# Expert rows added by the scattering DMA into two DRAM arrays

## The edit

`pair_rows` with its 16384 rows becomes two arrays `sums0` and `sums1` of 4096 rows, which are cleared by four DMAs of 2 MB during the attention part. The scatter now adds to a token's row; even blocks go to `sums0`, odd ones to `sums1`. Before it issues a scatter, GpSimd waits until the scatter two blocks earlier, the last one into the same array, has landed. VectorE no longer works out which choice a row is, and the tail loads two rows a token, with one addition.

```diff
-        pair_rows = dram("pair_rows", [N * TOPK, D])
+        sums = [dram(f"sums{i}", [N, D]) for i in range(SUMS)]      # SUMS = 2
...
+            def clear_sums(k, half):
+                at = half * N // 2
+                sp.dma_start(sums[k][at:at + N // 2, :].rearrange("(t p) d -> p t d", p=P),
+                             no_row[:, 0:D].unsqueeze(1).to_broadcast([P, NT // 2, D])).then_inc(s["sums_in"], 16)
+            over_tiles(sp, keep, {TB: lambda: clear_sums(0, 0), TB + 1: lambda: clear_sums(0, 1), TB + 2: lambda: clear_sums(1, 0),
+                                  TB + 3: lambda: clear_sums(1, 1), NT + 1: first_groups})
...
             def load_pairs(n, t):
-                ge(sp, s["y_half_d"], n - 3)
-                sp.dma_start(pr[:, t, :, :].rearrange("p k d -> p (k d)"), pairs_of[ds(P * n, P), :]).then_inc(pr_in[t], 16)
+                ge(sp, s["y_sum_d"], n - 3)
+                for k in range(SUMS):
+                    sp.dma_start(pr[:, t, k, :], sums[k][ds(P * n, P), :]).then_inc(pr_in[t], 16)
...
                 q = (r - 4) % SLOTS
-                ge_all(gp, (s["yb_d"], b4 + 1), (s["dest_d"], b4 + 1))
-                gp.indirect_dma_start(pair_rows, bass.IndirectOffsetOnAxis(ap=dest[:, q, :], axis=0), yb[:, q % 4, :], None,
-                                      bounds_check=N * TOPK - 1, oob_is_err=False).then_inc(yb_sent[q % 4], 16)
+                before = (q - SUMS) % 4
+                ge_all(gp, (s["yb_d"], b4 + 1), (s["dest_d"], b4 + 1), (yb_sent[before], 4 * (b4 - SUMS - before) + 16))
+                gp.indirect_dma_start(sums[q % SUMS], bass.IndirectOffsetOnAxis(ap=dest[:, q, :], axis=0), yb[:, q % 4, :], None,
+                                      bounds_check=N - 1, oob_is_err=False, compute_op=ALU.add).then_inc(yb_sent[q % 4], 16)
+            gp.wait_ge(s["sums_in"], 16 * 2 * SUMS)
...
-                    dve.scalar_tensor_tensor(out=is_e[:, :], in0=xb[:, r, EXPERT:EXPERT + TOPK], scalar=eb,
-                                             in1=choice_no[:, :], op0=ALU.is_equal, op1=ALU.mult,
-                                             accum_out=nth_choice[:, r % 2, :]).then_inc(s["nthc_d"], 1)
...
-                    dve.tensor_tensor(dest[:, r, :], nth_choice[:, r % 2, :], xb[:, r, META:META + 1], ALU.add).then_inc(s["dest_d"], 1)
+                    dve.tensor_copy(dest[:, r, :], xb[:, r, META:META + 1]).then_inc(s["dest_d"], 1)
...
-                    dve.tensor_tensor(y_half[:, t % 2, :, :], pr[:, t, 0:2, :], pr[:, t, 2:4, :], ALU.add).then_inc(s["y_half_d"], 1)
...
-                    dve.tensor_tensor(y_sum[:, t, :], y_half[:, t % 2, 0, :], y_half[:, t % 2, 1, :], ALU.add)\
-                        .then_inc(s["y_sum_d"], 1)
+                    dve.tensor_tensor(y_sum[:, t, :], pr[:, t, 0, :], pr[:, t, 1, :], ALU.add).then_inc(s["y_sum_d"], 1)
```

More of the change, by code:

```diff
@@ L45 @@
 NOWHERE = 1 << 20
+SUMS = 2
 WHOLE = float(1 << 23)
@@ L218, in adaln_kernel @@
         region_of = sb("region_of", [P, E])
-        choice_no = sb("choice_no", [P, TOPK])
         block_no = sb("block_no", [P, 2])
@@ L281, in adaln_kernel @@
         act_bT = view(4, P); yb = view(4, D)
-        is_e = sb("is_e", [P, TOPK]); is_e_w = sb("is_e_w", [P, TOPK]); nth_choice = sb("nth_choice", [P, 2, 1])
+        is_e_w = sb("is_e_w", [P, TOPK])
         wt = sb("wt", [P, SLOTS, 1]); dest = sb("dest", [P, SLOTS, 1], I32)
@@ L292, in weights_view @@
             return next_part(w13_area, w13_end, dims)
-        pr = weights_view(4, TOPK, D); y_half = weights_view(2, 2, D); y_sum = weights_view(4, D); y_gated = weights_view(2, D)
+        pr = weights_view(4, SUMS, D); y_sum = weights_view(4, D); y_gated = weights_view(2, D)
         out_t = weights_view(4, D)
@@ L299, in adaln_kernel @@
         flat = ps[:, :, :].rearrange("p b n -> p (b n)")
-        names = """c_in wmod_first_in wmod_in w_in wo_in wg_in shared_in experts_in tails_in nobody_in const_a const_done
+        names = """c_in wmod_first_in wmod_in w_in wo_in wg_in shared_in experts_in tails_in nobody_in const_a const_done sums_in
             tanh_done silu_twice silu_done wide_done modcol_mm modcol_done row_mods_mm gate_steps modrow_done
@@ L312, in adaln_kernel @@
             g_mm u_mm gate_s_d act_s_d z_mm ws2_gated_d x2_d
-            xbT_mm xbT_d up_mm gate_d actb_d actT_mm actT_d down_mm yb_d wt_d nthc_d dest_d
-            y_half_d y_sum_d y_gated_d out_d""".split()
+            xbT_mm xbT_d up_mm gate_d actb_d actT_mm actT_d down_mm yb_d wt_d dest_d
+            y_sum_d y_gated_d out_d""".split()
         s = {n: sem(n) for n in names}
@@ L327, in adaln_kernel @@
         out_rows = out.rearrange("b s d -> (b s) d")
-        pairs_of = pair_rows.rearrange("(t k) d -> t (k d)", k=TOPK)
         x_parts = (0, 2, 12, 22, NT)
@@ L424, in first_groups @@
                 load_group(1, 1)
-            over_tiles(sp, keep, {NT + 1: first_groups})
+            def clear_sums(k, half):
[4 more added lines that the diff above has]
+                                  TB + 3: lambda: clear_sums(1, 1), NT + 1: first_groups})
             for g in range(2, EARLY):
@@ L496, in _ @@
             gp.iota(region_of[:, :], [[REGION, E]], base=0, channel_multiplier=0, allow_small_or_imprecise_dtypes=True)
-            gp.iota(choice_no[:, :], [[1, TOPK]], base=0, channel_multiplier=0, allow_small_or_imprecise_dtypes=True)
             gp.iota(block_no[:, :], [[P, 2]], base=0, channel_multiplier=1, allow_small_or_imprecise_dtypes=True)
-            gp.iota(token4[:, :], [[0, 1]], base=0, channel_multiplier=TOPK, allow_small_or_imprecise_dtypes=True)
+            gp.iota(token4[:, :], [[0, 1]], base=0, channel_multiplier=1, allow_small_or_imprecise_dtypes=True)
             gp.wait_ge(s["const_a"], made)
@@ L1100, in step @@
                     ge(dve, s["meta_d"], t4.n + 1)
-                    dve.tensor_scalar(token4[:, :], token4[:, :], float(TOPK * P), None, ALU.add).then_inc(s["token_d"], 1)
+                    dve.tensor_scalar(token4[:, :], token4[:, :], float(P), None, ALU.add).then_inc(s["token_d"], 1)
                     ge(dve, s["weight_d"], t4.n + 1)
@@ L1209, in expert_step @@
                                              accum_out=wt[:, r, :]).then_inc(s["wt_d"], 1)
-                    ge(dve, s["nthc_d"], b0 + 1)
                     ge(dve, s["wt_d"], b0 + 1)
-                    dve.tensor_tensor(dest[:, r, :], nth_choice[:, r % 2, :], xb[:, r, META:META + 1], ALU.add).then_inc(s["dest_d"], 1)
+                    dve.tensor_copy(dest[:, r, :], xb[:, r, META:META + 1]).then_inc(s["dest_d"], 1)
                 if b3 is not None:
@@ L1228, in sums_of_choices @@
                 for t in (2 * pair, 2 * pair + 1):
-                    dve.wait_ge(pr_in[t], 16 * (k + 1))
-                    ge(dve, s["y_sum_d"], 4 * k + t - 1)
-                    dve.tensor_tensor(y_half[:, t % 2, :, :], pr[:, t, 0:2, :], pr[:, t, 2:4, :], ALU.add).then_inc(s["y_half_d"], 1)
-                for t in (2 * pair, 2 * pair + 1):
                     n = 4 * k + t
-                    dve.wait_ge(s["y_half_d"], n + 1)
+                    dve.wait_ge(pr_in[t], 16 * SUMS * (k + 1))
                     ge(dve, s["y_gated_d"], n - 3)
-                    dve.tensor_tensor(y_sum[:, t, :], y_half[:, t % 2, 0, :], y_half[:, t % 2, 1, :], ALU.add)\
-                        .then_inc(s["y_sum_d"], 1)
+                    dve.tensor_tensor(y_sum[:, t, :], pr[:, t, 0, :], pr[:, t, 1, :], ALU.add).then_inc(s["y_sum_d"], 1)
             for k in range(GROUPS):
```

## What the kernel has to compute

```python
scores = softmax(xf @ Wg)                      # T = 4096 tokens, E = 32
weights, indices = top_k(scores, 4)
y = zeros_like(xf)
for e in range(E):
    # tok, w: the tokens of expert e and their weights
    out = swiglu(xf[tok], W1[e], W2[e], W3[e]) * w[:, None]
    y = y.at[tok].add(out)
z = swiglu(xf, Ws1, Ws2, Ws3)                  # shared expert
return x + gb * (y + z)
```

## The kernel as it stood

| what | value |
|---|---|
| the profiled execution's own time | 775.32 us |
| its span in the trace | 773.7 us |
| PE / DVE / ACT / POOL busy over the span | 88% / 73% / 50% / 51% |
| PE busy from 480 to 600 us (expert loop) | 120.00 of 120.00 us, granted clock 1.00 |
| DMA share from 480 to 600 us | 0.51, 157 GB/s |
| DMA share from 688 to 745 us (tail, PE busy 52.83 us) | 0.91, 308 GB/s |
| DMA share from 745 to 774 us (tail, PE busy 8.79 us) | 0.58, 192 GB/s |
| traffic by slices of 19.3 us, from 619 us on | 162, 159, 119, 134, 322, 301, 290, 147 GB/s |

### Profiler output for the unedited kernel

One profiled execution on the slowest core, in us unless ns is written; L12 is line 12 of the kernel. 1 busy time (PEld: TensorE's weight loads), 2 busy tenths in 40 slices (PEclk: granted clock), 3 DMA queues, 4 the chain that ended last, 5 costly groups with the idle time before them and its releaser, 6 DMA issues.

```text
span 773.7 us, 19254 instructions
## 1 busy us (share of the span) xinstructions
PE 677.7 (88%) x4501; PEld 499.2 (65%) x4502; DVE 561.6 (73%) x2557; ACT 388.5 (50%) x1014; POOL 394.9 (51%) x467
## 2 busy tenths in 40 slices
PE   6788898888888889888795999999999999979990
PEld 5356566555566556565453888888888888835550
DVE  2887899999999999999563566656565556527774
ACT  1354456555455555555322666666666666620100
POOL 3014355444654455544561566666666566547665
PEclk9997999999999999999897999999999999998996
DMA  9996111111211111111365554555555455339984
GB/s 292 309 302 217 51 71 64 64 57 65 73 61 66 55 71 71 57 64 65 127 208 169 151 161 153 155 158 155 159 155 159 143 162 159 119 134 322 301 290 147
DMA packets 73826, 111.52 MB, mean 144 GB/s; under 512 B 11446, under 2 KB 56379, under 8 KB 73792
## 3 DMA queue, kind: packets, MB, share of 16 engines
q1 hardware_dynamic: 57088, 72.15, 30.8%
q0 software_dynamic: 14592, 36.87, 12.9%
q10 hardware_dynamic: 2112, 2.10, 0.9%
HBM read 63.47 MB, written 51.78 MB: 149 GB/s over the span
## 4 chain that ended last, share of the span: by engine, by line
PE 70%; ACT 8%; issue 7%; DMA 6%; DVE 4%; POOL 3%; POOLq 1%; SPq 1%; ACTq 0%; DVEq 0%
PE ps L776 17%; PE ps L798 8%; PE ps L673 6%; PE ps L648 5%; PE ps L791 4%; ACT work L821 4%; PE ps L635 4%; PE ps L624 4%; PE ps L668 3%; PE ps L681 3%; PE ps L618 3%; ACT work L857 2%; PE ps L738 2%; PE ps L785 2%; PE ps L743 2%
## 5 line engine op out<-in xcount | busy, mean ns | idle before, releaser
L557 POOL DMA_INDIRECT pair_rows<-work,dest x160 | 157.4, 984 | 120.1 <-issue 93.5
L519 POOL DMA_INDIRECT slots<-row,slot_i x128 | 127.7, 998 | 112.9 <-DVE slot_i L1104 86.4
L776 PE MATMUL ps<-w,work 128*128 x640 | 166.7, 383 | 0.5 <-issue 0.3
L776 PEld LDWEIGHTS ps<-w,work 128*128 128x128 f32 x640 | 121.9, 192 | 19.2 <-issue 2.9
L1217 DVE COPY work<-ps 128x128 f32<-128x128 f32 x160 | 46.7, 292 | 77.2 <-PE ps L785 75.1
L821 ACT ACTIVATE work<-ps 128x1024 f32<-128x1024 f32 x64 | 65.9, 1031 | 63.0 <-PE ps L624 63.0
L798 PE MATMUL ps<-w2e,work 128*128 x320 | 95.9, 382 | 0.7 <-DVE work L1217 0.5
L901 ACT ACTIVATE work<-ps,wt 128x256 f32<-128x256 f32 x160 | 75.7, 473 | 14.7 <-PE ps L798 2.5
L891 ACT ACTIVATE work<-ps 128x128 f32<-128x128 f32 x160 | 44.3, 277 | 64.3 <-PE ps L776 64.3
L894 ACT COPY work<-ps 128x256 f32<-128x256 f32 x160 | 59.5, 372 | 25.4 <-PE ps L791 17.4
L791 PE MATMUL ps<-ident,work 128*128 128x128 f32 x320 | 61.9, 276 | 8.2 <-DMA work<-slots 8.2
(11 more groups left out here) (180 smaller groups left out, 1380.1 us busy)
## 6 DMA issues: line engine op xcount, KB each, us to landing
work<-slots SPq DMA_DIRECT2D x160, 136.0 KB
w<-pair_rows SPq DMA_DIRECT2D x32, 512.0 KB, 4.7
w2e<-in_L_ffn_W_dram SPq DMA_DIRECT2D x1, 4096.0 KB, 24.0
h2T_dram<-work SPq DMA_DIRECT2D x32, 128.0 KB
out_dram<-w SPq DMA_DIRECT2D x32, 128.0 KB, 3.7
x_all<-in_L_attn_x_dram SPq DMA_DIRECT2D x3, 1280.0 KB, 12.9
pair_rows<-work,dest POOLq DMA_INDIRECT x160
slots<-no_row SPq DMA_DIRECT2D x17, 136.0 KB, 2.9
```

The lines of the kernel that those rows point to most:

```text
L519: gp.indirect_dma_start(slots, bass.IndirectOffsetOnAxis(ap=slot_i[:, tile.p, k:k + 1], axis=0), row[:, tile.p, :], None).then_inc(scatter ...
L557: gp.indirect_dma_start(pair_rows, bass.IndirectOffsetOnAxis(ap=dest[:, q, :], axis=0), yb[:, q % 4, :], None, bounds_check=N * TOPK - 1, ...
L776: mm = pe.matmul(ps[:, 2 + q % 2, 0:2 * HE], xbT[:, q, j, :], w13[:, ds(e, 1), j, :].rearrange("p o n -> p (o n)"), start=(j == 0), stop=( ...
```

## Forecast, written ahead of the run

TensorE set the loop's pace before; with the change, scatter landings would, at 2.2 us a block. Terms: 773 + 86 (loop) - 13 (tail) = 846 us; predicted 842 us, range 768 to 925.

## Timing with the edit

New time over old: 1.1536, so slower.

The kernel takes 891.84 us (median of 4 runs, 889.72 to 894.85) against 772.74 us for the kernel before beside it: 1.1536 times as long, 95% interval 1.15 to 1.1573.

A forecast was written before the change was run, and what follows sets the result against it.

The forecast's parts named there:

- the test that decides: Expert loop: it keeps its 1.63 us a block only if a scatter's landing with its issue stays under 3.26 us.
- the way back to TensorE: Expert loop: the wait for a landing moves back through four yb buffers to ScalarE and TensorE, so lies on the path.
- whose landing was read: Expert loop: scatter data were taken to land 3.7 to 7.3 us after the issue, 4.7 us in the middle.
- The estimate of 4.4 us: Expert loop: landing of an adding scatter, between 3.21 and 4.7 us; fewer transfers shorten it, reading the row lengthens it.
- what is in a pair's period: Expert loop: two blocks cost one landing of 4.4 us, 2.2 us a block instead of 1.63.
- the loop's growth: Expert loop: 150 blocks with rows, each going from 1.63 to 2.2 us, add 86 us.
- The blocks without rows: Expert loop: some 150 of 160 blocks carry rows; only those were counted as slower than 1.63 us.
- the tail: After the loop: half the reads and one sum fewer; eight tiles remain after about 745 us, saving 13 us.
- the clearing: Attention part: clearing 8 MB while the DMA is nearly idle costs 0 to 5 us.
- The way to the other side: Expert loop: landing stays under 3.26 us, pace stays 1.63 us, only the tail shows, 760 us; faster 0.18.

## Looking back

### Why the prediction had the direction and fell short in size

**The main cause.** Two blocks of the expert loop now share one scatter's way from issue to landing. With the adding that is 3.8 us (median), GpSimd issues the next 0.85 us after the landing, and a pair so takes about 4.65 us where TensorE's work on two blocks takes 3.26 us. The part of the span from the first scatter to the last grew from 261.4 to 377.4 us, 116.0 of the 117.1 us by which the profiled span grew. The full loss needs both halves of the change: with the wait for the scatter two blocks back but plain writes the kernel took 794.84 us, with the adding spread over four arrays, so that this wait no longer bit, 813.33 us, with neither 772.76 us, and with both 891.84 us (the kernel before: 772.74 us). Alone they cost 22 and 41 us, together 119 us over the run with neither.

**The adding alone** costs through GpSimd: its instruction takes 1.56 us instead of 0.98 us, and with the shortest gap, 0.30 us, a scatter takes 1.86 us of GpSimd, more than TensorE's 1.63 us a block. Spread over four arrays, the adding scatters followed each other at just that pace through the whole loop. **The wait alone** costs because 2.6 us to a plain landing and 0.87 us to the next issue are 3.5 us for two blocks, against TensorE's 3.26. **Together** the adding makes the landing that is waited for about 1.2 us longer, of which 0.58 us is GpSimd's longer instruction at its start. Blocks without rows show that part alone: the loop's last scatter, which carries none, landed after 2.12 us as a plain write and after 2.70 us adding over four arrays.

**Right: the test that decides.** The prediction said that the loop keeps its pace only while a scatter with its issue fits into two blocks of TensorE, 3.26 us, and that the wait otherwise comes onto the path. It does: TensorE's busy time fell from 100 to 77.71 us in the stretch from 500 to 600 us.

**Wrong: the way back to TensorE.** The forecast led the wait through the four `yb` buffers to ScalarE. ScalarE did wait 66.3 us for landings of scatters, but VectorE waited 227.3 us. Before VectorE works out a block's weights and row numbers, it waits until the scatter eight blocks earlier has landed, and what TensorE needs from it for other blocks stands behind that wait. Of TensorE's idle time in the loop 65.3 us ended with VectorE's L1224, and 6.2 us with ScalarE's L900. The size of the loss doesn't hang on this, since the same landing ends all these waits.

**Wrong: whose landing was read.** The prediction read 4.7 us "to landing" for the tile `pair_rows` and took it for a scatter's. It is the tail's: an answer by tile counts every DMA that reads or writes the tile, and the line of the tail's loads alone, in the kernel before, gives the very same three numbers:

```profile
L463 SPq DMA_DIRECT2D w<-pair_rows x32: 337/338/432, 688.4 to 759.2; - x32
...
DMA to landing us min/median/max: 3.7/4.7/7.3
```

Those loads move 512 KB each, a scatter 128 KB at most. The page of before has no time to landing at all for the scatters, since hardly any engine waited for one. With the wait kept and the adding left out a scatter landed after about 2.6 us, with both after 3.8 us. The estimate of 4.4 us, which was set a little below 4.7, came near 3.8 by luck: the base was too high, and the price of the adding, put below what fewer transfers in flight give back, was too low.

**Wrong: what is in a pair's period.** The estimate of 4.4 us was halved to 2.2 us a block. The 0.85 us between a landing and the next issue was left out; so was GpSimd's longer instruction, though that is within the landing's 3.8 us. The measured mean is 377.4 / 159 = 2.37 us from scatter to scatter, and the loop's growth 116 us instead of 86. That adding makes the instruction itself longer, so that even four arrays stay at 1.86 us a block, was not among the terms. The blocks without rows, put at TensorE's pace, went mostly at GpSimd's 1.86 us; for some ten blocks that is 2 us.

**Mis-sized: the tail, 4.4 us saved instead of 13.** The forecast let TensorE's shared work end near 745 us, with eight tiles left for GpSimd and the end soon after them. The last of that work ended at 754.6 us (750.90 + 3.72) before the change and at 876.2 us after it:

```profile
750.90 3.72 PE L658 MATMUL ps<-ws_gated,w 128*128 128x256 f32 x16 [0.84 <-DVE w L1122]
```

```profile
872.44 3.72 PE L664 MATMUL ps<-ws_gated,w 128*128 128x256 f32 x16 [0.84 <-DVE w L1128]
872.86 0.79 POOL L571 TENSOR_TENSOR w<-w,modrow 128x256 f32<-128x256 f32 x1 [3.00 <-DVE w L1234]
...
881.49 0.72 POOL L571 TENSOR_TENSOR w<-w,modrow 128x256 f32<-128x256 f32 x1
...
882.48 0.72 POOL L575 TENSOR_TENSOR w<-w,x_all 128x256 f32<-128x256 f32 x1 [0.27 <-POOL w L571]
883.16 0.72 POOL L571 TENSOR_TENSOR w<-w,modrow 128x256 f32<-128x256 f32 x1
```

From the last scatter to that point it took 68.4 us before and 68.5 us (876.2 - 807.7) after; what follows it shrank from 19.1 to 14.6 us. GpSimd's turn is as forecast: eight tiles from 872.86 us on, each 1.67 us. But it starts 65.2 us after the last scatter, where the forecast has 58.8 (745 - 686.2), and after its last instruction (885.82 + 0.72 = 886.54) the span goes on for 4.3 us, of which the forecast had about 2.

The adding also takes a part of the tail's gain back. With plain writes TensorE's tail work ended 64.2 and 65.3 us after the last scatter, and the tail from the last scatter to the end took 79.7 and 80.1 us, against 83.1 and 83.5 us in the two kernels that add. The tail's loads wait for the last scatter. It landed after 2.12 us with plain writes and after 4.34 us in the kernel of the change, but after 2.70 us with the adding over four arrays, where the tail was no shorter; so why the adding costs the tail some 3 us stays open.

**Left out of the sum: the clearing.** It was put at 0 to 5 us and entered as none; the first scatter starts 5.5 us later than before, and 5.4 to 6.9 us later in the three other kernels that clear. No run of the change without the clearing was made, so that these us are the clearing's is read from the stage in which they arise. GpSimd's scatters into `slots` run 1.8 us ahead of those before up to 184 us and 7.6 us behind from 238 us on. The four clears are issued from 182.3 to 219.0 us, where the DMA share is 0.64 and 0.65 (180 to 200 and 200 to 220 us) against 0.16 and 0.20 before. The lag is down to 5.6 us at the last of these scatters.

Together: the forecast's sum of 846 us + 30 (loop) + 9 (tail) + 5 (clearing) = 890 us, against 891.84 us measured.

**The way to the other side was not open.** The prediction's strongest rival was that an adding scatter lands within 3.26 us, that the loop keeps its pace and that only the tail's gain shows. The adding ones landed after 3.8 us, and even a plain one, with the time to the next issue, took 3.5 us for its pair.

The Trainium skill, "DMA: Bandwidth & Descriptors", section "Anatomy of one DMA — SWDGE (gpsimd) path", gives a fit of 2.0 us plus the bytes at 436 GB/s for a DMA that GpSimd issues; for 128 KB that is an estimate of 2.3 us. The plain scatters, about 2.6 us from issue to landing, come near it; the adding ones, at 3.8 us, lie well over it, and the measurement decides.

The same page of the Trainium skill, section "Rules for kernel authors", says that an accumulating DMA reads its destination and writes it later with nothing holding the bytes in between, and asks for a wait on the earlier one's semaphore. That is the wait that costs here; no run here shows a lost addition, since none left two adding transfers in flight on one array.

### What to carry to other kernels

The scatter into rows of its own needed no order, and its latency stayed hidden behind four buffers; the adding one waits until the one before into the same array has landed, so latency becomes pace. Before such a change, add the time to the next issue to the landing, which counts from the issue and so has GpSimd's instruction in it, and divide by the arrays in turn: (3.8 + 0.85) / 2 = 2.3 us against the 1.63 us that the loop allows. Then look at GpSimd's own time for a scatter, with its gap: with four arrays its 1.86 us is the floor. And take a latency from the line of the very transfer: an answer for a whole tile mixes all that touch it.

### What the runs showed of the hardware that was not expected

Adding costs GpSimd time at the issue: 1.56 us instead of 0.98 us for the same 128 rows, also in blocks where every row is out of bounds. It also loads the DMA engines. From 500 to 600 us GpSimd's queue took 6048 / 42 = 144 packets for a scatter, against 2943 / 62 = 47 before; over the whole kernel, attention part included, it took 29,952 instead of 14,592 for the same 36.9 MB. In the same stretch it took 43.0% of the 16 engines' time for 42 adding scatters, against 19.4% for 62 plain ones before: 43.0 / 42 = 1.02 us of all engines each, against 19.4 / 62 = 0.31 us.

```profile
q0 software_dynamic: 6048, 4.77, 43.0%
...
sums<-work,dest POOLq DMA_INDIRECT x42, 3.8
```

```profile
q0 software_dynamic: 2943, 7.23, 19.4%
```

This is GpSimd's queue in that stretch, after the change and before it: packets, MB, share of 16 engines. The load of the DMA engines is not what limits the loop: spread over four arrays, 54 such scatters in the same 100 us brought the DMA share to 0.84 and still followed GpSimd's gaps of 0.30 us.
